# A 64-expert layer inside a twelve-layer decoder: slot numbers by search over tokens, token-stationary experts in column strips

**Profile.** One profiled execution on the slowest core, in us unless ns is written; L12 is line 12 of the kernel. 1 busy time (PEld: TensorE's weight loads), 2 busy tenths in 40 slices (PEclk: granted clock), 3 DMA queues, 4 the chain that ended last, 5 costly groups with the idle time before them and its releaser, 6 DMA issues.

```text
span 4278.5 us, 58156 instructions
## 1 busy us (share of the span) xinstructions
PE 3256.7 (76%) x21320; PEld 2207.3 (52%) x21320; DVE 2533.6 (59%) x4773; ACT 1150.8 (27%) x2207; POOL 703.4 (16%) x666
## 2 busy tenths in 40 slices
PE   6864567777565668999999997897897889766763
PEld 4543467666344554566666653434435457544542
DVE  3347832023878673899999983455553246688323
ACT  2213310100222232566666651111111112233110
POOL 1120001011000000455555540000000000000012
PEclk8876755578777786999999998798898989876776
DMA  1000010400000001333333312000000000000122
GB/s 39 0 0 11 7 53 20 132 22 6 0 0 0 10 12 47 110 105 104 104 103 104 104 54 73 1 1 1 0 1 16 0 0 0 19 8 15 40 85 74
DMA packets 107797, 158.43 MB, mean 37 GB/s; under 512 B 23813, under 2 KB 62282, under 8 KB 106954
## 3 DMA queue, kind: packets, MB, share of 16 engines
q1 hardware_dynamic: 104714, 148.20, 11.6%
q0 software_dynamic: 2944, 8.39, 0.6%
HBM read 145.52 MB, written 11.01 MB: 37 GB/s over the span
## 4 chain that ended last, share of the span: by engine, by line
PE 51%; issue 30%; DVE 11%; POOL 3%; DMA 2%; ACT 2%; SPq 0%; DVEq 0%; POOLq 0%; ACTq 0%
PE banks L1945 6%; PE banks L2297 6%; PE banks L1907 5%; PE banks L1902 5%; PE banks L1308 3%; PE banks L2306 3%; PE banks L1276 3%; PE banks L1520 2%; PE banks L1293 2%; PE banks L1934 2%; PE banks L369 2%; PE banks L1915 1%; PE banks L2332 1%; DVE work L403 1%; POOL work L201 1%
## 5 line engine op out<-in xcount | busy, mean ns | idle before, releaser
L201 POOL TENSOR_TENSOR work<-work,mhalf 128x1 f32<-128x1 f32 x160 | 89.3, 585 | 2162.8 <-DVE work L229 2162.8
L2039 DVE SCALAR_TENSOR_TENSOR work<-banks,weights,work 128x496 f32<-128x496 f32 (+2 forms) x408 | 298.2, 733 | 70.5 <-ACT work L1998 45.6
L425 PE MATMUL banks<-ident,work 128*128 128x128 f32 x640 | 115.5, 362 | 196.6 <-DVE work L967 111.2
L1945 PE MATMUL banks<-work 128*128 128x256 f32 x1024 | 255.1, 392 | 1.0 <-DVE work L2127 1.0
L2297 PE MATMUL banks<-work 128*96 128x512 f32 x512 | 241.5, 616 | 4.7 <-ACT work L2508 4.7
L1907 PE MATMUL banks<-work,weights 128*128 128x512 f32 x512 | 242.3, 596 | 3.0 <-ACT work L2003 3.0
L1902 PE MATMUL banks<-work,weights 128*128 128x512 f32 x512 | 242.3, 596 | 0.0
L2427 DVE TENSOR_TENSOR work<-banks,weights 96x512 f32<-96x512 f32 x256 | 158.6, 678 | 125.7 <-PE banks L2297 125.2
L2181 POOL TENSOR_TENSOR work<-work 128x512 f32<-128x512 f32 x128 | 165.7, 1295 | 306.6 <-PE banks L1934 301.5
L425 PEld LDWEIGHTS banks<-ident,work 128*128 128x128 f32 x640 | 108.5, 194 | 208.1 <-DVE work L967 115.5
L211 DVE TENSOR_TENSOR work<-banks,work 128x256 f32<-128x256 f32 x112 | 47.6, 425 | 257.8 <-PE banks L1308 109.3
(11 more groups left out here) (379 smaller groups left out, 6735.6 us busy)
## 6 DMA issues: line engine op xcount, KB each, us to landing
weights<-in_mamba_in SPq DMA_DIRECT2D x128, 258.5 KB, 2.7
work<-decay_rows SPq DMA_DIRECT2D x256, 128.0 KB, 3.0
weights<-in_mamba_out SPq DMA_DIRECT2D x128, 129.0 KB, 2.1
weights<-in_moe_w1v SPq DMA_DIRECT2D x16, 768.0 KB, 6.8
weights<-in_moe_w SPq DMA_DIRECT2D x16, 384.0 KB, 7.6
weights<-in_moe_w SPq DMA_DIRECT2D x16, 352.0 KB, 3.5
x<-in_x SPq DMA_DIRECT2D x1, 2048.0 KB, 8.7
work<-in_ctx SPq DMA_DIRECT2D x32, 64.0 KB, 1.9
```

The costliest lines, as they stand in the source:

```text
L425: ins = pe.transpose(m.bank(j, u // 4)[:, (u % 4) * P:(u % 4 + 1) * P], m.pr[:, j, u * P:(u + 1) * P], m.ident[:])
L1945: ins = pe.matmul(m.flat(6 + t // 2)[:, (t % 2) * D:(t % 2 + 1) * D], of_tile(m.h4[:, n % 4, :], t), m.wos[:, n % 2, :], start=(c == 0 and ...
L2039: ins = dve.scalar_tensor_tensor(y3[:, :, shift:S], x3[:, :, 0:S - shift], tap[:, 3 - shift:4 - shift], y3[:, :, shift:S], ALU.mult, ALU.add)
```

**Timings so far.**

| | before |
|---|---|
| time, median of 3 | 4281.36 us |
| profiled execution, its own time | 4280.5 us |
| its span | 4278.5 us |
| PE busy | 3256.7 us (76%) |
| DVE busy | 2533.6 us (59%) |
| ACT busy | 1150.8 us (27%) |
| POOL busy | 703.4 us (16%) |
| mean granted TensorE clock | 0.812 of full speed |
| bytes over DMA | 158.43 MB |

**Computes.**

```python
def _moe(x, router_w, w1, v1, w2):        # E = 64 experts, K = 8, F = 96, C = 32 slots an expert
    T = x.shape[0]                        # T = 2048; tokens come as (position, batch)
    logits = x @ router_w.T
    probs = jax.nn.softmax(logits, axis=-1)
    wts, idx = jax.lax.top_k(probs, K)
    wts = wts / jnp.sum(wts, axis=-1, keepdims=True)
    ...
    pos = jnp.arange(R) - starts[e_s]     # rank of the token among those of its expert
    valid = pos < C
    pos_c = jnp.minimum(pos, C - 1)
    xg = jnp.zeros((E, C, D), x.dtype).at[e_s, pos_c].add(jnp.where(valid[:, None], x[tok_s], 0.0))
    h = jax.nn.silu(jnp.einsum('ecd,efd->ecf', xg, w1)) * jnp.einsum('ecd,efd->ecf', xg, v1)
    y = jnp.einsum('ecf,efd->ecd', h, w2)
    yr = y[e_s, pos_c] * jnp.where(valid, w_s, 0.0)[:, None]
    return jnp.zeros((T, D), x.dtype).at[tok_s].add(yr)
x = _layernorm(x + _L0_ffn_ref(x, ...), axis=-1)
```

**Change tried.** Slots are found otherwise: each selected token gets the value 4096 minus its order number, the values are turned to expert-major (64 x 2048), and four searches for the eight largest, with the found values replaced between them, give 32 tokens an expert. Four small matmuls spread them over the slots. Router weights are written to DRAM beside the rows of x and come with the gather, which has a semaphore for each four quads. The up-projection has the slots stationary, 32 columns an expert in four column strips, and 192 moving columns; the hidden tile is transposed before the down-projection. The four stages of a quad are interleaved one quad apart. The weight ring is eight quads deep, the first two of them loaded with the layer's other weights; quads 5 to 7 lie over the routing buffers. The back product is no longer in pairs: its one-hot matrices are made two tiles ahead, and the norm is done for four tiles together.

```diff
 def l2_sync(sp, m, L):
-    sp.dma_start(m.scratch["x_rows"].rearrange("(t p) d -> p t d", p=P), m.x[:, :, :]).then_inc(L.s("x_in_dram"), 16)
...
+    rows = m.scratch["moe_rows"].rearrange("(s t h) c -> h s t c", t=NT, h=2)
+    for h in range(2):
+        sp.dma_start(rows[h][:, :, 0:D], m.x[64 * h:64 * h + 64, :, :]).then_inc(L.s("x_in_dram"), 16)
...
+    for q in range(2, 5):
+        load(q)
+    sp.wait_ge(*L.after("w_kept", 1))
+    for h in range(2):
+        sp.dma_start(rows[h][:, :, D:ROW2], m.wt[64 * h:64 * h + 64, :, :]).then_inc(L.s("w_in_dram"), 16)
+    sp.wait_ge(*L.after("w_in_dram", 32))
+    sp.wait_ge(*L.after("found", 1))
+    for q in range(5, 8):
+        load(q)
+    for q in range(8, NS):
+        sp.wait_ge(*L.after("slot_y_ready", q - RING2 + 1))
+        load(q)
 def l2_pe(pe, m, L):
...
-    for T in range(NT):
-        pe.wait_ge(*L.after("place_matrix", T + 1))
-        for s in range(NS):
-            ins = pe.matmul(m.flat(5)[:, s * 5:(s + 1) * 5], m.big[:, T % 2, s * P:(s + 1) * P], m.rh[:, T, s, :],
-                            start=(T == 0 and s == 0), stop=(T == NT - 1), skip_group_check=True)
-        ins.then_inc(L.s("slot_sums"), 1)
...
+    for e in range(4):
+        ins = pe.matmul(m.flat(4)[e * C2:(e + 1) * C2, 0:NS], m.vs, w["l2_pick"][:, e * NS:(e + 1) * NS], start=True, stop=True)
+    ins.then_inc(L.s("spread_ready"), 1)
...
-            for v in range(2):
-                for e in range(4):
-                    for k in range(2):
-                        ins = pe.matmul(m.bank(j, 1)[0:F2, v * P + e * C2:v * P + (e + 1) * C2], ring[:, e, v, k, :],
-                                        m.sgT[:, j, k, e * C2:(e + 1) * C2], start=(k == 0), stop=(k == 1))
...
+            for k in range(2):
+                for e in range(4):
+                    ins = pe.matmul(m.flat(2 + q % 2)[e * C2:(e + 1) * C2, 0:2 * F2], m.sgT[:, q % 2, k, e * C2:(e + 1) * C2],
+                                    up[:, e, :, k, :], start=(k == 0), stop=(k == 1))
+            ins.then_inc(L.s("hidden_ready"), 1)
...
+            pe.transpose(m.flat(4 + q % 2)[0:F2, 0:P], m.h2[:, q % 2, :], m.ident[:]).then_inc(L.s("hT_ready"), 1)
...
+        for q in range(NS):
+            ins = pe.matmul(m.flat(T % 8)[:, 0:D], m.big[:, T % 2, q * P:(q + 1) * P], m.yw[:, q, :], start=(q == 0), stop=(q == NS - 1))
+        ins.then_inc(L.s("y_ready"), 1)
 def l2_act(act, m, L):
...
+            act.activation(m.sg2[:, q % 2, :], m.flat(2 + q % 2)[:, 0:F2], ACT.Silu).then_inc(L.s("silu_kept"), 1)
 def l2_dve(dve, m, L):
...
+    dve.wait_ge(*L.after("valT_kept", GROUPS))
+    for r in range(C2 // 8):
+        then(dve.max(m.vs[:, 8 * r:8 * r + 8], m.valT))
+        if r < C2 // 8 - 1:
+            then(dve.match_replace(out=m.valT, in_to_replace=m.vs[:, 8 * r:8 * r + 8], in_values=m.valT, imm_value=-1.0))
+    dve.memset(m.pause[:, :], 0.0).then_inc(L.s("found"), 1)
...
+    one_hot(0)
+    one_hot(1)
     for T in range(NT):
...
+        dve.wait_ge(*L.after("y_ready", T + 1))
+        if T + 2 < NT:
+            one_hot(T + 2)
+        if t == 1 and g:
+            normalise(g - 1)
 def l2_pool(pool, m, L):
...
+    pool.tensor_tensor(m.wt, m.wt, m.rrec.unsqueeze(2).to_broadcast([P, NT, E2]), ALU.mult).then_inc(L.s("w_kept"), 1)
     pool.wait_ge(*L.after("slots_known", 1))
...
+    pool.wait_ge(*L.after("w_in_dram", 32))
+    for q in range(NS):
+        pool.indirect_dma_start(m.xg[:, q, :], None, m.scratch["moe_rows"],
+                                bass.IndirectOffsetOnAxis(ap=m.tid[:, q:q + 1].bitcast(mybir.dt.uint32), axis=0))\
+            .then_inc(L.s("gathered%d" % (q // 4)), 16)
```

More of the change, by code:

```diff
@@ L1213, in l2_names @@
 def l2_names():
[L1214 to L1220, removed]
+    n = per_tile("x_written", "r_kept", "stats_ready", "aggr_ready", "back_matrix", "y_ready", "slot_x_T", "slot_xT_kept",
+                 "hidden_ready", "silu_kept", "h_kept", "hT_ready", "hT_kept", "slot_y_ready", "slot_y_kept")
@@ new lines, in l2_names @@
+    n.update({k: GROUPS for k in ("var_ready", "rstd_ready", "xsT_ready", "xsT_kept", "logits_ready", "logits_kept", "top_known",
+                                  "val_kept", "valT_ready", "valT_kept", "own_weights")})
+    n.update({k: 1 for k in ("shifted", "route_exp", "masked", "rec_ready", "w_kept", "found", "spread_ready", "slots_known")})
+    n.update({"x_in_dram": 32, "w_in_dram": 32, "route_step": 26})
+    n.update({"gathered%d" % c: 16 * 4 for c in range(4)})
+    for u in range(RING2):
+        n["quad_loaded%d" % u] = 32 * (NS // RING2 - (u < 2))
@@ L1221, in l2_names @@
     return n
 def l2_places(m, ar):
[L1225 to L1230, removed]
-    m.big = ar.take([2, SLOTS])
-    m.rh = ar.take([NT, NS, 5])
@@ L1233, in l2_places @@
[L1233 to L1236, removed]
-def l2_sync(sp, m, L):
-    sp.dma_start(m.scratch["x_rows"].rearrange("(t p) d -> p t d", p=P), m.x[:, :, :]).then_inc(L.s("x_in_dram"), 16)
[L1242 to L1250, removed]
+    m.top, m.rsum, m.rrec = ar.take([NT, 8]), ar.take([NT]), ar.take([NT])
@@ new lines, in l2_places @@
+    m.vs, m.idxf, m.idx, m.tid, m.valid = ar.take([C2], E2), ar.take([NS]), ar.take([NS]), ar.take([NS]), ar.take([NS])
+    m.tidT, m.wsl4, m.wsl = ar.take([NT, NS]), ar.take([NS, 4]), ar.take([NS])
+    m.xg, m.yw = ar.take([NS, ROW2]), ar.take([NS, D])
+    m.sgT, m.sg2, m.h2, m.hT2 = ar.take([2, 2, P]), ar.take([2, F2]), ar.take([2, F2]), ar.take([2, P])
+    m.r4 = ar.take([2, 4, D])
+    m.bn4, m.mv4, m.va4, m.rs4 = ar.take([4, 6]), ar.take([4, 2]), ar.take([4]), ar.take([4])
+    m.own = [ar.take([2560]) for _ in range(3)]
@@ new lines, in l2_places, with load @@
+    start = ar.at
+    m.xsT = ar.take([2, 2, 512])
+    m.lg, m.sel, m.tmp, m.wt, m.val = (ar.take([NT, E2]) for _ in range(5))
+    m.valT = ar.take([TOK], E2)
+    end, ar.at = ar.at, start
+    m.over = [ar.take([2560]) for _ in range(3)]
+    assert ar.at <= end
+    ar.at = start
+    m.big = ar.take([2, SLOTS])
+    ar.at = end
+def l2_sync(sp, m, L):
+    rows = m.scratch["moe_rows"].rearrange("(s t h) c -> h s t c", t=NT, h=2)
+    for h in range(2):
+        sp.dma_start(rows[h][:, :, 0:D], m.x[64 * h:64 * h + 64, :, :]).then_inc(L.s("x_in_dram"), 16)
+    def load(q):
+        up, down = l2_quad(m, q)
+        done = L.s("quad_loaded%d" % (q % RING2))
+        sp.dma_start(up, m.dram["moe_w1v1"][q]).then_inc(done, 16)
+        sp.dma_start(down, m.dram["moe_w2"][q]).then_inc(done, 16)
+    for q in range(2, 5):
[10 more added lines that the diff above has]
+        load(q)
@@ L1255, in l2_pe, with transposes, logits @@
     pe.wait_ge(m.s_w[2], 16 * m.n_w[2])
-    with pe.Fori(0, GROUPS) as g:
-        pe_group_T(pe, m, L, g, [m.flat(0), m.flat(1)])
+    def transposes(g):
+        if g >= 2:
+            pe.wait_ge(*L.after("xsT_kept", g - 1))
+        for h in range(2):
+            for q in range(4):
+                ins = pe.transpose(m.flat(2 * (g % 2) + h)[:, q * P:(q + 1) * P], m.x[:, 4 * g + q, h * P:(h + 1) * P], m.ident[:])
+        ins.then_inc(L.s("xsT_ready"), 1)
+    def logits(g):
         pe.wait_ge(*L.after("xsT_kept", g + 1))
+        if g >= 2:
+            pe.wait_ge(*L.after("logits_kept", g - 1))
@@ L1259, in l2_pe @@
         for q in range(4):
             for k in range(2):
-                ins = pe.matmul(m.flat(2)[:, q * E2:(q + 1) * E2], m.xsT[:, k, q * P:(q + 1) * P], w["l2_rw"][:, k, :],
+                ins = pe.matmul(m.flat(4 + g % 2)[:, q * E2:(q + 1) * E2], m.xsT[:, g % 2, k, q * P:(q + 1) * P], w["l2_rw"][:, k, :],
                                 start=(k == 0), stop=(k == 1))
         ins.then_inc(L.s("logits_ready"), 1)
[L1265 to L1270, removed]
@@ L1271, in l2_pe, with turn @@
-    ins.then_inc(L.s("places_ready"), 1)
-    for T in range(NT):
-        pe.wait_ge(*L.after("place_matrix", T + 1))
-        for s in range(NS):
-            ins = pe.matmul(m.flat(5)[:, s * 5:(s + 1) * 5], m.big[:, T % 2, s * P:(s + 1) * P], m.rh[:, T, s, :],
-                            start=(T == 0 and s == 0), stop=(T == NT - 1), skip_group_check=True)
-        ins.then_inc(L.s("slot_sums"), 1)
-    with pe.Fori(0, NS // 2) as i:
-        for j in range(2):
-            pe.wait_ge(*L.after("slot_x_kept", 2 * i + j + 1))
+    def turn(g):
+        pe.wait_ge(*L.after("val_kept", g + 1))
+        if g >= 2:
+            pe.wait_ge(*L.after("valT_kept", g - 1))
+        for q in range(4):
+            ins = pe.transpose(m.flat(6 + g % 2)[0:E2, q * P:(q + 1) * P], m.val[:, 4 * g + q, :], m.ident[:])
+        ins.then_inc(L.s("valT_ready"), 1)
@@ new lines, in l2_pe @@
+    transposes(0)
+    transposes(1)
+    logits(0)
+    transposes(2)
+    logits(1)
+    transposes(3)
+    logits(2)
+    logits(3)
+    for g in range(GROUPS):
+        turn(g)
+    pe.wait_ge(*L.after("found", 1))
+    pe.wait_ge(*L.after("logits_kept", GROUPS))
+    for e in range(4):
```

(236 more changed lines are left out.)

52 lines of the change are left out of this document (8 added, 44 removed).

**Estimate beforehand.** The changed layer was taken as a chain of phases with little overlap, so each phase's loss is the kernel's. Savings of 116, 103 and 57 us sum to 276, or 4005 us; 4010 was taken, range 3975 to 4060.

**Outcome.** The edit saved 6.8% of the run time.

The changed kernel takes 3990.41 us (median of 4 runs, 3986.4 to 3993.77) against 4281.99 for the kernel before in the same comparison: ratio 0.932, 95% interval 0.9304 to 0.9336, or 291.6 us less. The profiled execution took 3990.36 us, its span 3988.7 us. PE is busy 3051.0 us (76%), DVE 2499.0 (63%), ACT 1148.5 (29%), POOL 680.5 (17%); the mean granted clock is 0.835 and DMA moved 159.36 MB.

The account below looks back on a forecast made before the run.

Parts of the forecast that it names:

- Routing and slots: Changed layer up to the first gather: 56 us instead of 172, 116 less.
- The search: Finding slots before the gather: four searches and three replacements over 2048 values, 7 x 2.3 = 16 us.
- slot numbers and weights to DRAM: Last part before the first gather: writing these to DRAM was put at 10 us.
- The router: Start of the changed layer, choosing experts for tokens: put at 30 us.
- The place products: Products with the place matrices before the first gather, 109.4 us: claimed to go, with the prefix sums.
- Gather and experts: First gather to start of the one-hot return of results: 66 us instead of 169, 103 less.
- A quad: Expert phase: 3.3 us of TensorE for each of 16, with up-projection 1.3 to 1.9 us, column strips overlapping.
- first gathered chunk: Start of the expert phase: 7.5 us for the first chunk of gathered rows.
- the ring hides the loads: Expert phase: weight loads stay hidden behind the work, so no time was added for them.
- Strips or ring: Expert phase: overlapping column strips give up-projection of 1.3 to 1.9 us; the weight ring hides loads; 103 us less together.
- Back product: Last phase of the layer: one-hot matrices a tile ahead, TensorE 16 x 6.9 = 110 us plus 10, 57 less.
- The strongest way to slower: Changed layer: searches ten times dearer (+145), strips in series (+60), gather starving behind loads (+75), near 4290 us; slower 0.01.

**Why the prediction was right.**

The forecast was 4010 us in a range of 3975 to 4060; the kernel took 3990.4 us. The main cause of the outcome, as forecast, is that three phases that follow each other each lost what had held them, and they add up: 128 us of routing, 108 of gather and experts, 56 of the back product, 293 us in the layer and 291.6 in the kernel. The largest is shown alone: with only the new routing the kernel took 4164.0 us and the layer fell from 519.2 to 390.7 us, while the other two phases kept 169 and 177 us. The mechanisms of routing and back product were right. In the gather and expert phase the total of the sum was near by luck, since its errors cancel.

- Routing and slots, said to take 56 us instead of 172: 44.4. The search was sized well (16 us said, 16.4 measured; eight-largest search and replacement of 2048 values take 2.29 and 2.27 us each), and so were slot numbers and weights to DRAM (10 said, 9.2 measured). The router was over-sized: 30 us said, for which the forecast names no row, 18.7 measured, the selection of experts included. Before, it took 33.6 us up to the first selection of experts, group by group and at a granted clock of 0.50; now its four groups are interleaved and the clock was 0.87. How much is due to each was not tried. The place products, 109.4 us before, are gone and nothing has taken their time.
- Gather and experts, said to take 66 us instead of 169: 61.0. A quad was put at 3.3 us of TensorE and 6 us were given for filling, 59 us in all; it was sized in part from a row of the kernel before (down products of two quads, 1.94 us) that ran at a granted clock of 0.50. While weights are there a quad takes 1.97 us, at the full clock and with both products, on stationary tiles of 32 columns in four strips, overlapping; with the loads of the second half left out everything behind the first gathered chunk took 34.2 us. That term was 25 us too high. The step "the ring hides the loads" failed: from the eleventh quad on, each waits for its weights and takes 4.4 us, and the same stretch took 49.6 us with all loads, 15 more. The first gathered chunk came 11.4 us after its first issue, not 7.5, a term for which the forecast names no row. It was right for a gather that has the DMA to itself: 7.1 us in the kernel with a weight ring only three quads deep, which has no weight block under way then. What the forecast left out is that the blocks loaded ahead delay the gather. So 25 us too much stood against 15 and 4 us too little, and the sum was 5 us off.
- Strips or ring: the forecast used both and did not say which carries the gain. Neither does alone. With the weights stationary in the up-projection as before, but the deep ring kept, the phase took 118.8 us; with the strips, but a ring three quads deep, 134.7; with both and the interleaving of stages undone 169.0. The two losses, 58 and 74 us, add up to 131 us where undoing all costs 108. So they overlap in part; which part of the 108 belongs to the interleaving was not tried.
- Back product, said to take 120 us instead of 177: 121.1. The reason held to the point: with the back product in pairs of tiles as before, and all else changed, the kernel took 4048.4 us and this phase 176.8, of the difference 39 us TensorE waiting for one-hot matrices and norm and 17 us the same matmuls at a lower clock (0.85 against 0.96).
- Not in the sum: two of the weight blocks now come with the small weights during the sublayer before and stand in the queue ahead of its context tiles. That sublayer took 4.0 us more, and 6.4 us less again once the blocks were loaded in their own layer, where they cost nothing (gather and experts 60.6 us).

The strongest way to slower that was named (slow searches, strips in series, a starving gather) did not come about; of its parts only the gather came later than said, by 4 us.
